# Causal convolution inside a fused block: from VectorE multiply-adds to four accumulating TensorE projections of shifted tokens

### What is the reference?

```python
h = _rms(hidden_states, input_ln_w)
xz = h @ in_proj_w                       # 128 -> 2 x 256
x, z = jnp.split(xz, 2, axis=-1)
xt = jnp.transpose(x, (0, 2, 1))
y = conv_general_dilated(xt, conv_w[:, None, :], padding=[(K_CONV - 1, 0)], feature_group_count=D_INNER, ...)
y = y + conv_b[None, :, None]            # depthwise, causal, 4 taps
x = jax.nn.silu(jnp.transpose(y, (0, 2, 1)))
proj = x @ x_proj_w                      # gives dt, B and C
...
hstate = hstate * dA + (dt_t * x_t)[..., None] * B_t[:, None, :]   # 16 states per channel
y_t = jnp.einsum('bdn,bn->bd', hstate, C_t)
...
ff = jax.nn.silu(hn @ gate_w) * (hn @ up_w) @ down_w               # the dense layer
```

### What was edited?

The weights of x and of each tap are multiplied in setup, so that x's projection and the convolution become one sum of four matmuls over the normalised tokens, shifted by 0 to 3 places in a padded tile. Silu reads that sum from PSUM, with the bias. The tap copies, the padded x tile and the multiply-adds go. The tap weights are loaded to all partitions by a broadcast.

```diff
-        sq_a, rms_a, hn = part(GT), part(GT), part(GT)
+        sq_a, rms_a = part(GT), part(GT)
+        w_conv = part(K * DI).rearrange("p (k d) -> p k d", k=K)
         PAD = K - 1 + S
...
+        hn_pad = part(GB * PAD).rearrange("p (b t) -> p b t", b=GB)
+        hn = hn_pad[:, :, K - 1:PAD]
...
-                (conv_w[:, :, :], io["L0_attn_conv_w"].rearrange("(h p) k -> p h k", p=P)),
+                (w_conv[:, :, :].rearrange("p k d -> p (k d)"), io["L0_attn_conv_w"].partition_broadcast(P)),
...
-            def a_in(j, first):
+            def a_in_x(j):
                 pe.wait_ge(s["a_hn"], j + 1)
-                for h in range(2):
-                    c = h if first == A_X else 2 + h
-                    mm(a_take(first + h, j)[:, :], w_in[:, c * P:(c + 1) * P], hn, start=True, stop=True)\
+                for h in range(H):
+                    w = a_take(A_X + h, j)
+                    for k in range(K):
+                        last = mm(w[:, :], w_conv[:, k, h * P:(h + 1) * P], hn_pad[:, :, k:k + S], start=(k == 0), stop=(k == K - 1))
+                    last.then_inc(s[f"a{h}_full"], 1)
+
+            def a_in_z(j):
+                for h in range(H):
+                    mm(a_take(A_Z + h, j)[:, :], w_in[:, DI + h * P:DI + (h + 1) * P], hn, start=True, stop=True)\
                         .then_inc(s[f"a{h}_full"], 1)
...
-                    a(a_in, A_X), c(c_dense, 0, 0), c(c_dense, 1, 0), a(a_in, A_Z), total(2)
+                    a(a_in_x), c(c_dense, 0, 0), c(c_dense, 1, 0), a(a_in_z), total(2)
...
-            def a_xcopy(j):
-                positive(act, s["a_conv"], j)
-                positive(act, s["a_silu"], j)
-                for h in range(H):
-                    filled(act, "a", A_FREED, A_X + h, j)
-                    f(conv[:, h], AW[h][:, :].rearrange("p (b t) -> p b t", b=GB), ACT.Identity,
-                      scale=conv_w[:, h, K - 1:K], bias=conv_b[:, h:h + 1])
-                    f(xpad[:, h, :, K - 1:PAD], AW[h][:, :].rearrange("p (b t) -> p b t", b=GB), ACT.Copy)\
-                        .then_inc(s["a_xpad"], 1)
...
             def a_silu_x(j, q):
-                act.wait_ge(s["a_conv"], j + 1)
-                f(xs_[:, q, :, :].rearrange("p h t -> p (h t)"), conv.rearrange("p h b t -> p (h b t)"), ACT.Silu)\
-                    .then_inc(s["a_silu"], 1)
+                for h in range(H):
+                    filled(act, "a", A_FREED, A_X + h, j)
+                    f(xs_[:, q, h, :], AW[h][:, :], ACT.Silu, bias=conv_b[:, h:h + 1]).then_inc(s["a_silu"], 1)
...
-                    da(8), a(a_xcopy), c(c_silu_, 0)
+                    da(8), a(a_silu_x, qa), c(c_silu_, 0)
...
-                    a(a_silu_x, qa), c(c_silu_, 3)
+                    c(c_silu_, 3)
...
+            setup(dve.tensor_tensor(w_conv[:, :, :], w_conv[:, :, :], w_in[:, 0:DI].unsqueeze(1).broadcast_to([P, K, DI]), ALU.mult))
...
-            def a_conv(j, taps):
-                for k in taps:
-                    for h in range(H):
-                        ...
-                        last = dve.scalar_tensor_tensor(conv[:, h], xpad[:, h, :, k:k + S], conv_w[:, h, k:k + 1], conv[:, h],
-                                                        ALU.mult, ALU.add)
...
-                elif n == 5:
-                    a(a_conv, (0,))
                 elif n == 6:
-                    c(c_dense_product, 1), a(a_conv, (1, 2))
+                    c(c_dense_product, 1)
```

More of the change, by code:

```diff
@@ L46 @@
 WEIGHTS = 16 * 21
-POOL_SETUP, DVE_SETUP = 21, 20
+POOL_SETUP, DVE_SETUP = 21, 21
 GATE_ROWS = 9
-A_LINKS, C_LINKS = 6, 15
+A_LINKS, C_LINKS = 4, 15
 EXP_LN = "natural_log_exp_and_others"
@@ L76, in build @@
             "a0_full", "a1_full", "c0_full", "c1_full",
-            "a_dve", "a_act", "a_mv", "a_rstd", "a_shift", "a_xn", "a_h", "a_sq", "a_ln", "a_rms", "a_hn", "a_xpad", "a_conv",
+            "a_dve", "a_act", "a_mv", "a_rstd", "a_shift", "a_xn", "a_h", "a_sq", "a_ln", "a_rms", "a_hn",
             "a_zs", "a_silu", "a_proj_copy", "a_proj_ms", "a_proj_rs", "a_dtn", "a_dtnt",
@@ L109, in build @@
         neg_a = sb("neg_a", [P, H, NS])
-        conv_w, conv_b = sb("conv_w", [P, H, K]), sb("conv_b", [P, H])
+        conv_b = sb("conv_b", [P, H])
         dt_b, d_skip, d_diag = sb("dt_b", [P, H]), sb("d_skip", [P, H]), sb("d_diag", [P, H, P])
@@ L130, in build @@
         xn = part(GT).rearrange("p (t d) -> p t d", t=TG)
-        sq_a, rms_a, hn = part(GT), part(GT), part(GT)
+        sq_a, rms_a = part(GT), part(GT)
+        w_conv = part(K * DI).rearrange("p (k d) -> p k d", k=K)
         PAD = K - 1 + S
-        xpad = part(H * GB * PAD).rearrange("p (h b t) -> p h b t", h=H, b=GB)
-        conv = part(H * GT).rearrange("p (h b t) -> p h b t", h=H, b=GB)
+        hn_pad = part(GB * PAD).rearrange("p (b t) -> p b t", b=GB)
+        hn = hn_pad[:, :, K - 1:PAD]
         proj_sq = part(TG * XP).rearrange("p (t c) -> p t c", t=TG)
@@ L214, in build @@
         bc_rows = nc.dram_tensor("bc_rows", (2, 2, NS, GT), F32, kind="Internal").ap()
-        A_FREED = [("a_h", 1, 1), ("a_ln", 1, 1), ("a_xpad", 2, 1), ("a_xpad", 2, 2), ("a_zs", 2, 1), ("a_zs", 2, 2),
+        A_FREED = [("a_h", 1, 1), ("a_ln", 1, 1), ("a_silu", 2, 1), ("a_silu", 2, 2), ("a_zs", 2, 1), ("a_zs", 2, 2),
                    ("a_proj_copy", 1, 1), ("a_dtnt", 1, 1), ("a_relu", 2, 1), ("a_relu", 2, 2)]
@@ L549, in a_ssq @@
                 mm(a_take(A_SSQ, j)[:, :], ones[:, :], sq_a, start=True, stop=True).then_inc(s["a1_full"], 1)
-            def a_in(j, first):
+            def a_in_x(j):
                 pe.wait_ge(s["a_hn"], j + 1)
-                for h in range(2):
-                    c = h if first == A_X else 2 + h
-                    mm(a_take(first + h, j)[:, :], w_in[:, c * P:(c + 1) * P], hn, start=True, stop=True)\
+                for h in range(H):
[6 more added lines that the diff above has]
+                    mm(a_take(A_Z + h, j)[:, :], w_in[:, DI + h * P:DI + (h + 1) * P], hn, start=True, stop=True)\
                         .then_inc(s[f"a{h}_full"], 1)
             def a_proj(j, q):
-                pe.wait_ge(s["a_silu"], j + 1)
+                pe.wait_ge(s["a_silu"], H * (j + 1))
                 w = a_take(A_PROJ, j)
@@ L1062, in _ @@
             setup(dve.memset(da[:, :, :, :, :], 0.0))
-            setup(dve.memset(xpad[:, :, :, 0:K - 1], 0.0))
+            setup(dve.memset(hn_pad[:, :, 0:K - 1], 0.0))
             dve.wait_ge(s["mod_ps"], 1)
@@ L1116, in a_hn @@
                 dve.wait_ge(s["a_rms"], j + 1)
-                dve.scalar_tensor_tensor(hn, h_t[:, q, :], ln_in[:, :], rms_a, ALU.mult, ALU.mult).then_inc(s["a_hn"], 1)
-            def a_conv(j, taps):
-                for k in taps:
-                    for h in range(H):
-                        if k == 0:
-                            dve.wait_ge(s["a_xpad"], H * j + h + 1)
-                        last = dve.scalar_tensor_tensor(conv[:, h], xpad[:, h, :, k:k + S], conv_w[:, h, k:k + 1], conv[:, h],
-                                                        ALU.mult, ALU.add)
[L1127 to L1130, removed]
+                dve.scalar_tensor_tensor(hn, h_t[:, q, :].rearrange("p (b t) -> p b t", b=GB), ln_in[:, :],
+                                         rms_a.rearrange("p (b t) -> p b t", b=GB), ALU.mult, ALU.mult).then_inc(s["a_hn"], 1)
             def a_ms(j):
@@ L1401 @@
             a = a.reshape(H, P).T
+        if name == "L0_attn_conv_w":
+            a = a.T.reshape(K * DI)
         a = _np.ascontiguousarray(a)
```

### What does the profiler show before the change?

One profiled execution on the slowest core, in us unless ns is written; L12 is line 12 of the kernel. 1 busy time (PEld: TensorE's weight loads), 2 busy tenths in 40 slices (PEclk: granted clock), 3 DMA queues, 4 the chain that ended last, 5 costly groups with the idle time before them and its releaser, 6 DMA issues.

```text
span 1044.7 us, 10482 instructions
## 1 busy us (share of the span) xinstructions
PE 785.6 (75%) x2407; PEld 380.9 (36%) x2408; DVE 736.8 (71%) x992; ACT 472.4 (45%) x844; POOL 397.4 (38%) x275
## 2 busy tenths in 40 slices
PE   4547588878876887788678768877877657988992
PEld 3223233333433333333333333333333324555551
DVE  4269997878888788888588898878784242444445
ACT  1557636546563656466356636563442312222220
POOL 2015552454335444534344354445434041323231
PEclk9859979898998999998979899989889777999996
DMA  7044442323333323323232323334355001101105
GB/s 199 0 104 115 130 122 80 104 67 105 90 94 90 101 79 94 112 71 103 71 101 79 99 89 106 78 89 111 95 171 164 1 26 38 35 30 35 35 25 169
DMA packets 68145, 91.59 MB, mean 88 GB/s; under 512 B 7104, under 2 KB 30992, under 8 KB 68112
## 3 DMA queue, kind: packets, MB, share of 16 engines
q1 hardware_dynamic: 65552, 85.98, 29.7%
q0 software_dynamic: 2560, 5.27, 1.4%
HBM read 82.81 MB, written 8.41 MB: 87 GB/s over the span
## 4 chain that ended last, share of the span: by engine, by line
PE 49%; DVE 21%; ACT 13%; issue 13%; DMA 1%; SPq 1%; POOL 1%; DVEq 1%; ACTq 0%; POOLq 0%
PE bank L596 10%; PE bank L668 9%; PE bank L745 7%; DVE hs L1255 6%; DVE bx L1246 5%; ACT da L955 5%; PE bank L759 4%; PE bank L654 3%; PE bank L611 3%; PE bank L586 2%; DVE prod_c L1173 2%; PE bx L752 2%; PE bank L564 1%; DVE a_or_experts L1125 1%; ACT act_c L917 1%
## 5 line engine op out<-in xcount | busy, mean ns | idle before, releaser
L453 POOL TENSOR_TENSOR hc<-hs,bcs 128x1024 f32<-128x1024 f32 x128 | 300.9, 2351 | 448.6 <-DVE bx L1246 448.4
L668 PE MATMUL bank<-hc,ident 128*128 128x512 f32 x512 | 268.8, 656 | 48.4 <-POOL hc L453 48.2
L1255 DVE TENSOR_TENSOR_SCAN hs<-da,bx 128x1024 f32<-128x1024 f32 x128 | 292.6, 2286 | 6.0
L955 ACT ACTIVATE da<-dt,neg_a 128x510 f32<-128x510 f32 x256 | 165.0, 708 | 14.1 <-DVE hs L1255 10.4
L668 PEld LDWEIGHTS bank<-hc,ident 128*128 128x128 f32 x512 | 102.8, 209 | 185.8 <-issue 112.7
L1246 DVE TENSOR_TENSOR bx<-keep,bcs 128x1024 f32<-128x1024 f32 x128 | 157.3, 1229 | 10.1 <-issue 6.5
L1173 DVE TENSOR_TENSOR prod_c<-act_c,bank 128x512 f32<-128x512 f32 x64 | 43.5, 679 | 60.7 <-PE bank L596 54.0
L917 ACT ACTIVATE act_c<-bank 128x512 f32<-128x512 f32 x64 | 38.2, 598 | 97.3 <-PE bank L596 97.2
L498 POOL DMA_INDIRECT ys_rows<-hs,row_idx x40 | 39.1, 977 | 112.1 <-ACT number L1028 87.0
L1353 DVE COPY da<-bx 128x512 f32<-128x512 f32 x40 | 27.7, 692 | 58.0 <-PE bx L752 57.9
L1027 ACT ACTIVATE hs<-bx 128x128 f32<-128x128 f32 x40 | 11.1, 278 | 111.9 <-PE bx L741 111.9
(11 more groups left out here) (213 smaller groups left out, 1039.4 us busy)
## 6 DMA issues: line engine op xcount, KB each, us to landing
bcs<-bc_rows SPq DMA_DIRECT2D x128, 512.0 KB, 4.7
a_or_experts<-in_L_ffn_W SPq DMA_DIRECT2D x16, 256.0 KB, 5.9
hs<-xs_rows SPq DMA_DIRECT2D x40, 64.5 KB, 1.8
x_all<-in_L_attn_hidden_states SPq DMA_DIRECT2D x8, 256.0 KB, 5.2
bcs<-in_L_ffn_W SPq DMA_DIRECT2D x8, 256.0 KB, 4.3
keep<-ys_rows SPq DMA_DIRECT2D x8, 256.0 KB, 4.7
out<-x_all SPq DMA_DIRECT2D x8, 256.0 KB, 3.5
ys_rows<-hs,row_idx POOLq DMA_INDIRECT x40, 2.2
```

The lines of the kernel that those rows point to most:

```text
L453: pool.tensor_tensor(hc[:, n % RING_P], hs[:, n % RING_H], bcs[:, n % RING_C, 1].unsqueeze(1).broadcast_to([P, H, GT]), ALU.mult)\
L668: last = mm(Y[h][:, :], ident[:, :], hc[:, n % RING_P, h, :], start=False, stop=(n == NS - 1))
L955: last = f(da[:, n % RING_A, h, :, 1:S], dt[:, q, h, :].rearrange("p (b t) -> p b t", b=GB)[:, :, 1:S], ACT.Exp, scale=neg_a[:, h, n:n + 1])
L1255: dve.tensor_tensor_scan(hs[:, n % RING_H].rearrange("p h t -> p (h t)"), da[:, n % RING_A].rearrange("p h b t -> p (h b t)"), bx[:, :], 0 ...
```

### What were the times without the change?

| | before |
|---|---|
| time, median of 3 runs | 1045.85 us (1042.82 to 1048.48) |
| the profiled execution | 1046.69 us, span 1044.7 us |
| PE, DVE, ACT, POOL busy | 785.6, 736.8, 472.4, 397.4 us |
| granted TensorE clock, mean | 0.895 |
| chain that ended last | PE 49%, DVE 21%, ACT 13%, issue 13% |
| 260 to 360 us: busy PE, DVE, ACT | 78.36, 84.38, 56.17 of 100 us, clock 0.93 |
| 150 to 700 us: DVE waiting at L1173 for PE L596 | 29.0 us in 23 waits |
| 150 to 700 us: DVE waiting at L1117 for ACT L847 | 20.3 us in 6 waits |

### What was predicted before the run?

TensorE, nearly always busy, was to bound the six full bodies and VectorE group 0's: +5 us, -4.5 us, first projection -1 to +5 us, setup +3 us, sum about +5.5 us, so 1051.5 us, range 1038 to 1063.

### What happened to the run time?

Run time went up by 1.0%.

| | before | after |
|---|---|---|
| time, median of 7 runs each | 1043.14 us (1041.62 to 1048.48) | 1053.67 us (1052.36 to 1059.12) |
| the profiled execution | 1046.69 us, span 1044.7 us | 1053.67 us, span 1051.7 us |
| PE, DVE, ACT, POOL busy | 785.6, 736.8, 472.4, 397.4 us | 825.4, 705.7, 456.3, 397.2 us |
| granted TensorE clock, mean | 0.895 | 0.889 |
| chain that ended last | PE 49%, DVE 21%, ACT 13%, issue 13% | PE 58%, DVE 18%, ACT 9%, issue 10% |

The changed kernel takes 1.0105 of the time, 95% interval 1.0076 to 1.0133: slower by about 1%. VectorE's busy time fell by 31 us (736.8 to 705.7) and TensorE's rose by 40 us.

The account below looks back on a forecast made before the run.

Parts of the forecast that it names:

- slower as the likeliest: Whole kernel: chances given were slower 0.48, same 0.30, faster 0.22.
- The mechanism that it gave for the dense layer: Six full bodies, input to down projection: six added matmuls (5.2 us) delay the down projection about 0.85 us; +5 us altogether.
- Group 0's body: Body without dense work, taken as bounded by VectorE: -4.5 us.
- setup: Before the groups: one added 128x1024 multiply of 1.2 us and a 512 KB broadcast load, together +3 us.
- the first projection: First input projection, running alone with a poor granted clock: between -1 and +5 us.
- the gaps that it named: TensorE gaps of 1.25, 1.41 and about 1 us around the z projection; gaps absorb about 4.3 us per steady group.
- VectorE waits instead of working: Full bodies: products reach VectorE later by nearly what the taps took; its waits for dense projections were 29.0 us before.
- The way to the other side: Dense stretch really paced by VectorE: 3 us back in each of seven bodies, about 1025 us; chance of faster 0.22.

### Why was the prediction right?

The forecast was 1051.5 us (1038 to 1063) and slower as the likeliest; measured were 1053.67 us against 1043.14, 1% slower. The mechanism that it gave for the dense layer held. That the time was met to 2 us is in part luck: the forecast was for 5.5 us more than the 1045.85 us known then, and the kernel became 10.5 us slower. Group 0's body came out 3.9 us worse than forecast, setup and the first projection about 5 us better, which cancel; the clock of the full bodies was missing; and the kernel before came out 2.7 us quicker over seven runs than over three.

- **The main cause: TensorE was nearly full where the matmuls went.** The forecast said that the six added matmuls, 5.2 us per group, would first fill TensorE's gaps, and then put off the down projection by 0.85 us in each of the six bodies that hold both the next group's input projection and the last group's dense layer. Measured: the stretch from the dense layer's norm product to the residual addition (the dense stretch) went from 30.22 to 31.29 us, +1.07 us in every one of the six, 6.4 us in all, with TensorE busy for 31.15 of the 31.29 us, where it had been busy for 27.08 of 30.23. So the gaps took in 4.1 of the 5.2 us; the forecast had 4.3, though the gaps that it named (1.25, 1.41 and about 1 us) make 3.7. Four kernels show why. With three of the four taps left out and nothing put in their place, the stretch took 27.58 us; with the taps kept on VectorE and the x projection done four times, 33.54 us. So the taps, with ScalarE's copies for them, were worth 2.64 us (30.22 to 27.58), the matmuls that replaced them cost 3.71 (27.58 to 31.29), and the difference is what each of these bodies lost there.
- **VectorE waits instead of working.** Said, and seen: its waits for the dense projections between 150 and 700 us went from 29.0 to 61.2 us, while its busy time fell by 31 us.
- **The way to the other side.** The forecast's rival was that VectorE paces the dense stretch, so that 3 us of the taps come back in each of seven bodies, to 1025 us. The half of it that concerns the taps is true: without three of them and without the added matmuls the kernel took 1021.15 us. What that rival missed is that the same stretch is also paced by TensorE, by turns.
- **Group 0's body was mis-sized.** It has no dense layer, and the forecast took it to be bounded by VectorE and 4.5 us shorter. It became 0.64 us shorter (74.70 to 74.06 us). TensorE held it back here as well: the x projection took 8.82 us (against 7.14 in the full bodies; the granted clock was 0.51 in its first 3.51 us), and the matmuls that sum the states and the next projection, in fixed order behind it, kept VectorE waiting. On TensorE's timeline after, with VectorE's wait in the last line:

```profile
85.34 8.82 PE L558 MATMUL bank<-a_or_experts 128*128 128x512 f32 x16 [2.22 <-DVE a_or_experts L1115]
...
95.90 5.31 PE L676 MATMUL bank<-hc,ident 128*128 128x512 f32 x12
...
101.05 1.92 PE L572 MATMUL bank<-w_xp,keep 128*128 128x96 f32 x16
...
103.92 0.42 DVE L1120 TENSOR_REDUCE proj_ms<-a_or_experts 128x4 f32<-128x256 f32 x1 [4.19 <-ACT a_or_experts L872]
```

  With three taps left out this body took 69.74 us, so the 4.5 us were there to be had (5.0 by this run); the matmuls took them.
- **Setup and the first projection were over-priced.** Setup was put at +3 us and came to +0.5 (the first group's statistics began at 25.14 instead of 24.62 us): the broadcast load did not delay the last weight, and only part of the 1.23 us multiply shows. The first x projection, put at -1 to +5 us, cost nothing: its sixteen records took 9.20 us, and group 0's body began at 68.33 instead of 68.45 us. The forecast took its poor clock from the third slice of the page, 52 to 78 us, but before the change this projection ran from 36.27 to 42.53 us, in the second.
- **The clock was missing from the sum for the full bodies.** In the part from the residual addition to the shared expert's gated sum, whose work did not change, the granted clock fell 6.1 us behind the addition in all six bodies after and in three of six before. The matmuls that sum the states took 3.46 to 3.78 us there instead of 1.98; in three of the six bodies TensorE made this up by a shorter wait (the next product that waits for VectorE starts 14.3 us behind the addition, as before), and what time was lost was lost further on, where the clock was low for longer (in the third body the shared expert's last product took 5.47 us instead of 3.84). The part became 7.7 us longer over the six bodies, of which other parts of the profiled execution gave some back. A filler matmul (one more product per group, whose result is overwritten) in the pause ahead of the fall brought the changed kernel from 1053.67 to 1046.22 us, and by its ratio from 1.0105 to 1.001 of the kernel before; the kernel before, which had the fall less often, won 3.8 us by the same filler (1045.17 to 1041.41). With it in both, 4.8 us are left, close to what the dense stretches (+6.4) and group 0's body (-1.4) come to. So the clock accounts for about half of the 10.5 us that the medians show (1053.67 - 1043.14): 3.7 us by what the filler won more in the changed kernel (7.5 - 3.8), or 5.7 us by what it left (10.5 - 4.8); the kernel before took 1043.14 us beside the changed one and 1045.17 us beside the others, hence the two figures. The rest is TensorE's added work. The mean granted clock of whole executions goes the same way: 0.889 to 0.891 in all seven of the changed kernel, and 0.891 to 0.901 in 19 of the kernel before, the quickest of which (1039.68 us) had 0.901 and the slowest (1049.64 us) 0.892. The Trainium skill tells of a like case in "TensorE: Matmul & The Clock Gate", section "HAM oscillation — how this bites in real kernels": a wait that returns in every tile of a loop has the array throttled anew in every tile. The trace agrees in that the fall returns in each of the six bodies; the pauses ahead of it, of 1.59 and 0.55 us, are shorter than the wait for a DMA in that section's case.

What stays open: why the fall comes in all six bodies of the changed kernel and only in some of the other. In the bodies shown the work and the pauses just ahead of it are the same in both traces (1.98 us of matmul between pauses of 1.6 and 0.55 us). The added matmuls do not decide it by themselves: with the taps kept on VectorE and the x projection done four times it came in three of six bodies, with three taps left out and no matmul added in four. It may hang on when the pauses come; that is not shown, as no run here moved them in time alone.

### What carries over to other kernels?

What moving work to another engine paid here was set by the slack of the receiver in the very stretch that received it, not over the whole span: TensorE was busy for 75% of this kernel, but for 27.1 of 30.2 us where the convolution went. Before such a change, remove the work without replacing it: here leaving out three taps, with no matmuls for them, was worth 24 us (1045.17 to 1021.15), and the replacement cost 32.5 us (1053.67 - 1021.15). And where a body repeats, look at what the clock does behind each short pause of TensorE; one more matmul per group in such a pause was worth 7.5 us in the changed kernel (1053.67 to 1046.22) and 3.8 us in the one before. A piece that takes longer is not yet a loss: follow it to the next wait, where it may be made up, as it was in three of the six bodies here.

### What was not expected of the hardware?

A pause of 1.59 us and one of 0.55 us, with 1.98 us of matmuls between them, were enough in this kernel for TensorE to go from a granted clock of 1.00 (2.4 GHz) to 0.56 in the next 3.25 us, which is 1.2 GHz for most of them, right behind 31 us of unbroken work; and the same pauses in the kernel before often were not. A slower TensorE then showed as the same four records in 3.46 us instead of 1.98. In two of the six bodies the clock had fallen before the second pause: there the matmuls between the two took 2.19 and 2.24 us (granted clock 0.88 and 0.86). Full work ahead of the pauses was no safeguard: with 31.15 of 31.29 us busy the clock fell in six of six bodies right behind it, with 27.08 of 30.23 us busy in three of six.

The shifted reads cost nothing by themselves: with the token offset of 0 to 3 in the padded tile, sixteen records took 7.14 us, and sixteen that read the tokens without a shift, in the kernel with the x projection done four times, took 7.13 us.
